# The end of a graph layer with experts: orders written out, expert numbers loaded singly, rows normalised earlier

**Profiler page.** The page is one execution under the profiler, slowest core; times in us unless marked ns, Lnnn a source line. Parts: engine busy times, 40 slices in busy tenths (PEclk is TensorE's granted clock), DMA queues, the critical chain, the costliest instruction groups (busy, mean ns, idle before and its releaser), DMA issues.

```text
span 762.1 us, 18809 instructions
## 1 busy us (share of the span) xinstructions
PE 713.3 (94%) x4791; PEld 629.4 (83%) x4791; DVE 642.4 (84%) x3101; ACT 480.1 (63%) x1506; POOL 444.4 (58%) x525
## 2 busy tenths in 40 slices
PE   4999999999999999999999999999999999758773
PEld 3888887789899998898998999999999999637663
DVE  4899999988889889988889889988988888747653
ACT  2567777666666666666666666666667666544551
POOL 4325555546666666656657666666666656555563
PEclk9999999999999999999999999999999999887998
DMA  9524444534443344444444443444444332343430
GB/s 270 141 81 133 126 138 148 161 119 134 153 136 119 122 149 154 147 148 153 133 135 145 148 124 114 133 148 148 142 141 140 100 99 84 109 154 90 134 104 1
DMA packets 92987, 100.15 MB, mean 131 GB/s; under 512 B 10379, under 2 KB 85192, under 8 KB 92882
## 3 DMA queue, kind: packets, MB, share of 16 engines
q1 hardware_dynamic: 76996, 65.96, 29.3%
q0 software_dynamic: 13008, 30.07, 10.8%
q10 hardware_dynamic: 2880, 2.92, 1.4%
HBM read 49.92 MB, written 54.72 MB: 137 GB/s over the span
## 4 chain that ended last, share of the span: by engine, by line
PE 86%; DVE 6%; issue 3%; ACT 1%; another core or an unknown queue 1%; DMA 1%; POOL 0%; POOLq 0%; DVEq 0%; ACTq 0%
PE ps_z12a L1204 11%; PE ps_z12b L1204 11%; PE ps_lgb L1204 9%; PE ps_z0a L1204 9%; PE ps_z0b L1204 8%; PE ps_lga L1302 6%; PE ps_z0b L1309 4%; PE ps_z0a L1309 4%; PE ps_z12b L1266 4%; PE ps_xt L1238 3%; PE ps_xt L1232 3%; PE ps_lgb L1340 3%; PE ps_z12a L1266 3%; PE ps_t L1290 2%; PE ps_t L1255 2%
## 5 line engine op out<-in xcount | busy, mean ns | idle before, releaser
L533 POOL DMA_INDIRECT out<-lent,tok x143 | 145.5, 1017 | 164.5 <-DVE lent L1159 150.2
L516 POOL DMA_INDIRECT rowbuf<-rows,idx x128 | 129.5, 1012 | 55.1 <-issue 30.1
L584 ACT CAST xth<-ps_xt 128x256 fp32r<-128x256 f32 x128 | 47.7, 373 | 110.9 <-PE ps_xt L1238 106.8
L481 POOL TENSOR_SCALAR x<-xin,nm,r 128x256 f32<-128x256 f32 x128 | 85.0, 664 | 26.0 <-PE ps_xt L1238 20.0
L1302 PEld LDWEIGHTS ps_lga<-swc,xft 128*128 128x128 f32 x512 | 76.8, 191 | 13.6 <-ACT xft L587 2.9
L657 ACT ACTIVATE x<-rin 128x256 f32<-128x256 f32 x143 | 86.9, 608 | 0.0
L600 ACT ACTIVATE od<-rows,oc,oa 128x256 f32<-128x256 f32 x128 | 77.1, 602 | 0.2 <-issue 0.2
L477 POOL TENSOR_TENSOR r<-ve,mhalf 128x4 f32<-128x4 f32 x32 | 33.2, 1036 | 62.4 <-ACT ve L630 62.1
L778 DVE TENSOR_TENSOR xtl<-ps_xt,xth 128x256 fp32r<-128x256 f32 x128 | 53.9, 421 | 18.4 <-ACT xft L587 16.4
L1302 PE MATMUL ps_lga<-swc,xft 128*128 128x16 f32 x512 | 66.2, 243 | 2.4 <-ACT xft L587 2.4
L613 ACT ACTIVATE e<-ps_t,svs 128x128 f32<-128x128 f32 x128 | 47.0, 367 | 20.8 <-PE ps_t L1290 18.9
(11 more groups left out here) (207 smaller groups left out, 2374.2 us busy)
## 6 DMA issues: line engine op xcount, KB each, us to landing
rin<-rowbuf SPq DMA_DIRECT2D x143, 130.0 KB
xin<-in_x SPq DMA_DIRECT2D x32, 512.0 KB, 4.1
out<-od SPq DMA_DIRECT2D x32, 512.0 KB
ain<-in_adj SPq DMA_DIRECT2D x32, 256.0 KB, 4.7
ewr<-in_ewT SPq DMA_DIRECT2D x16, 256.0 KB, 2.7
out<-lent,tok POOLq DMA_INDIRECT x143
rowbuf<-rin ACTq DMA_DIRECT2D x1, 2080.0 KB, 11.1
rowbuf<-rows,idx POOLq DMA_INDIRECT x128
```

What stands on the lines that cost most here:

```text
L481: pool.tensor_scalar(x0[:, g % 2, :], xin[:, g % BODY, :], nm1[:, q, g % G:g % G + 1], r1[:, q, g % G:g % G + 1], ALU.add, ALU.mult).then_ ...
L516: pool.indirect_dma_start(out=rowbuf, out_offset=bass.IndirectOffsetOnAxis(ap=idx[:, i:i + 1], axis=0), in_=rows[:, r, :], in_offset=None, ...
L533: pool.indirect_dma_start(out=out.rearrange("g n d -> (g n) d"), out_offset=bass.IndirectOffsetOnAxis(ap=tok[:, i % RY:i % RY + 1], axis=0 ...
```

**Starting point.**

- time, median of 3 runs (lowest to highest): 758.02 us (756.58 to 758.36)
- the profiled execution: its own time, its span: 763.86 us, 762.1 us
- busy: PE, DVE, ACT, POOL: 713.3, 642.4, 480.1, 444.4 us
- PE busy and granted clock, 40 to 560 us: 518.00 of 520 us, 1.00
- 640 to 660 us: 17.73 of 20 us, 1.00
- 660 to 680 us: 13.79 of 20 us, 0.83
- 680 to 700 us: 13.95 of 20 us, 0.66
- 700 to 720 us: 15.52 of 20 us, 1.00
- 720 to 740 us: 15.72 of 20 us, 1.00

**Reference program.**

```python
Xw = X @ Wv + bv
e = leaky_relu((Xw @ aw[:d, 0])[:, None, :] + (Xw @ aw[d:, 0])[:, :, None] + ab[0], 0.2)
alpha = A * exp(e);  T = alpha / (sum(alpha, -1) + 1e-12)
H = sum over k of (Xk @ Wk[k] + bk[k]),  Xk = T @ Xk;   gnn = relu(H)
...
probs = softmax(xf @ switch_w.T + switch_b);  routes = argmax(probs)
pos = place of the token among those of its expert;  keep = pos < capacity     # int(1.2 * 16384 / 16)
y = expert_w[routes] @ xf + expert_b[routes]
ffn = where(keep, y, xf) * max(probs)
...
x = x + gnn(layernorm(x), adj)
x = x + ffn(layernorm(x))
```

**Change tried.** After the first slot past the graphs, each engine's remaining work is written out in an order of its own, where before all engines went on by slots. TensorE loads four expert numbers at once for woven tiles and one for each later tile, with no check at run time; the address is given as an expression at each product, not kept in registers. ScalarE normalises three tiles ahead instead of two. SyncE reads row numbers four at a time.

```diff
 SyncE
-            def load_tile(i):
-                if i >= RI:
-                    sp.wait_ge(b_fin, i - RI + 1)
-                first = sp.value_load(tab_row[0:1, i:i + 1], min_val=0, max_val=TOP)
-                sp.dma_start(rin[:, i % RI, :], rowbuf[bass.ds(first, P, E), :]).then_inc(d_row[i % RI], 16)
+            def load_tiles(i, m):
+                _, firsts = nc.values_load_multi_w_load_instructions(
+                    tab_row[0:1, i:i + m], [mybir.EngineType.SP], min_val=0, max_val=TOP)
+                for i, first in zip(range(i, i + m), firsts):
+                    if i >= RI:
+                        sp.wait_ge(b_fin, i - RI + 1)
+                    sp.dma_start(rin[:, i % RI, :], rowbuf[bass.ds(first, P, E), :]).then_inc(d_row[i % RI], 16)
...
+            load_step(NG - 2)
+            load_step(NG - 1)
+            store(NG - 1)
 ScalarE
-                if i + 2 < NT:
-                    norm(i + 2)
+                if i + 3 < NT:
+                    norm(i + 3)
...
+            turned_rows(IT, BODY - 2)
+            norm(WOVEN)
+            norm(WOVEN + 1)
+            turned_rows(IT, BODY - 1)
+            row_moments(IT, G31)
+            high(WOVEN)
+            default_rows(IT, OUT_LEFT - IT * BODY)
+            norm(WOVEN + 2)
+            high(WOVEN + 1)
+            exponentials(IT, G31)
+            norm(WOVEN + 3)
+            for g in range(OUT_LEFT + 1, G31 + IT * BODY):
+                default_rows(IT, g - IT * BODY)
+            for i in range(WOVEN + 1, NT):
+                tile(i)
+                g = G31 + IT * BODY + i - WOVEN - 1
+                if g < B:
+                    default_rows(IT, g - IT * BODY)
 GpSimd
+            for g in range(OUT_LEFT - IT * BODY, G30):
+                row_scatter(IT, g)
+            tokens(IT, G30)
+            row_scatter(IT, G30)
+            row_factors(IT, G31)
+            for g in range(G30 + 1, G31):
+                row_scatter(IT, g)
+            tokens(IT, G31)
+            for g in range(G31, BODY):
+                row_scatter(IT, g)
+            for i in range(WOVEN - 1, NT):
                 scatter(i)
 VectorE (the last step and the last tiles' table; the routing of the last batch lies between, call by call)
+            finish(WOVEN - 1)
...
+            row_of_token(IT, G31)
+            finish(WOVEN + 1)
+            last_step(NG - 1)
+            for i in range(WOVEN + 2, NT):
                 tile(i)
+                if i < WOVEN + 8:
+                    last_tiles(i - WOVEN - 2)
 TensorE
-            def expert_of(i):
+            def experts_of(i, m):
                 pe.wait_ge(s_tab, step_of(i))
-                e = pe.value_load(tab_exp[0:1, i:i + 1], min_val=0, max_val=E - 1)
-                at[i] = [pe.snap(e * EW + t * D) for t in range(KT)], pe.snap(e * D)
+                _, at_i = nc.values_load_multi_w_load_instructions(
+                    tab_exp[0:1, i:i + m], [mybir.EngineType.PE], min_val=0, max_val=E - 1,
+                    skip_runtime_bounds_check_because="VectorE makes each entry by an AND with E - 1")
+                for j in range(m):
+                    at[i + j] = at_i[j]
...
-            w, bias = at.pop(i)
+            e = at.pop(i)
...
                 for part, t in PARTS:
                     ts = slice(t * P, (t + 1) * P)
-                    product(y, part, xth[:, c, ts], xtl[:, c, ts], ewh_f[:, bass.ds(w[t], D)],
-                            ewl_f[:, bass.ds(w[t], D)], start=(part == 0 and t == 0))
-                    if ahead is not None and (part, t) == (0, 1):
-                        expert_of(ahead)
+                    w = bass.ds(e * EW + t * D, D)
+                    product(y, part, xth[:, c, ts], xtl[:, c, ts], ewh_f[:, w], ewl_f[:, w],
+                            start=(part == 0 and t == 0))
+                    if WOVEN - 1 <= i < NT - 1 and i + 1 not in at and (part, t) == PARTS[1]:
+                        experts_of(i + 1, 1)
...
+            logits(IT, BODY - 2)
+            turned_rows(IT, BODY - 1)
+            turn(WOVEN)
+            turn(WOVEN + 1)
+            logits(IT, BODY - 1)
+            tile(WOVEN)
+            tile(WOVEN + 1)
+            for i in range(WOVEN + 2, NT):
                 tile(i)
```

More of the change, by code:

```diff
@@ L35 @@
 LAG_TILE = 16
-REST = 2
 def graph_then_experts(nc, x, adj, WvT, bv, aw, ab, Wk, bk, swT, sb_, ewT, eb, out):
@@ L333, in woven @@
             return i if 0 <= i < WOVEN else None
-        def tailed(it, k):
-            i = it * BODY + k - (B + 1 + REST) + WOVEN
-            return i if i >= WOVEN else None
+        IT, G30, G31 = PASSES - 1, BODY - 2 * G, BODY - G
+        OUT_LEFT = B - LAG_OUT + 1
         fill = rin[:, RI - 1, :]
@@ L416, in load_step @@
                     sp.wait_ge(s_tab, c - FIRST_STEP + 1)
-                    for i in range((c - FIRST_STEP) * G, (c - FIRST_STEP + 1) * G):
-                        load_tile(i)
-            for c in range(NG + 3):
+                    load_tiles((c - FIRST_STEP) * G, G)
+            for c in range(NG + 1):
                 if c >= 3:
@@ L433, in _ @@
                     load_biases()
-                if 2 <= c < NG + 2:
+                if c >= 2:
                     store(c - 2)
+            load_step(NG - 2)
+            load_step(NG - 1)
+            store(NG - 1)
             sp.wait_ge(s_tab, NG - FIRST_STEP + 1)
-            for i in range(STEPPED, NT):
-                load_tile(i)
+            for i in range(STEPPED, NT, G):
+                load_tiles(i, min(G, NT - i))
             for par in range(2):
@@ L490, in slot_fn @@
                 if g % G == 0 and valid(it, g):
[L492 to L495, removed]
+                    row_factors(it, g)
                 g = k - LAG_OUT
                 if valid(it, g):
-                    r = g % BODY
-                    b2 = g // G % 2
-                    i = b2 * G + g % G
                     if it * BODY + g == 0:
@@ L504, in slot_fn @@
                     if g % G == 0:
[L505 to L523, removed]
+                        tokens(it, g)
@@ new lines, in slot_fn, with row_factors, tokens @@
+                    row_scatter(it, g)
+            def row_factors(it, g):
+                r = g % BODY
+                pool.wait_ge(s_ve2, bat(it, g) + 1)
+                pool.tensor_tensor(rows[:, r:r + G, RSTD], ve2[:, g // G % 2, :], mhalf[:],
+                                   ALU.pow).then_inc(s_r2, 1)
+            def tokens(it, g):
+                r = g % BODY
+                pool.wait_ge(s_slot, bat(it, g) + 1)
+                if bat(it, g) > 0:
+                    pool.wait_ge(s_tok, bat(it, g))
+                    alone(pool)
+                    rp = (r - G) % BODY
+                    pool.tensor_scalar(rows[:, r:r + G, TOKEN], rows[:, rp:rp + G, TOKEN],
+                                       float(G * P), None, ALU.add).then_inc(s_tok, 1)
+                pool.wait_ge(s_tok, bat(it, g) + 1)
+                alone(pool)
@@ L525, in scatter, with row_scatter @@
+            def row_scatter(it, g):
+                r = g % BODY
+                i = g // G % 2 * G + g % G
+                pool.indirect_dma_start(
+                    out=rowbuf, out_offset=bass.IndirectOffsetOnAxis(ap=idx[:, i:i + 1], axis=0),
+                    in_=rows[:, r, :], in_offset=None, bounds_check=last_row, oob_is_err=False,
+                ).then_inc(d_scat[r // G], 16)
             def scatter(i):
@@ L558, in _ @@
             pool.wait_ge(s_pc, 12)
-            phase_a(pool, slot_fn, -LEAD_X0, LAG_OUT)
-            for i in range(WOVEN + LAG_OUT - REST - 2, NT):
+            phase_a(pool, slot_fn, -LEAD_X0, 1)
+            for g in range(OUT_LEFT - IT * BODY, G30):
[9 more added lines that the diff above has]
+            for i in range(WOVEN - 1, NT):
                 scatter(i)
@@ L585, in slot_fn @@
                 if valid(it, gx):
-                    act.wait_ge(s_xft, it * BODY + gx + 1)
-                    act.copy(xft[:], ps_xt[:, D:2 * D]).then_inc(s_xfe, 1)
+                    turned_rows(it, gx)
                 g = k - 1
@@ L593, in slot_fn @@
                 if valid(it, go):
[L595 to L601, removed]
+                    default_rows(it, go)
                 if valid(it, g):
@@ L619, in slot_fn @@
                 if g % G == 0 and valid(it, g):
[L620 to L623, removed]
+                    row_moments(it, g)
                 g = k + LEAD_STATS - G
@@ L632, in slot_fn @@
                 if g % G == 0 and valid(it, g):
-                    act.wait_ge(s_df, bat(it, g) + 1)
-                    act.activation(ex[:], df[:], ACT.Exp).then_inc(s_ex, 1)
+                    exponentials(it, g)
                 m = piece_at(it, k + 1)
@@ L642, in slot_fn, with turned_rows, default_rows, row_moments @@
                     norm(i)
[L643 to L650, removed]
+            def turned_rows(it, g):
+                act.wait_ge(s_xft, it * BODY + g + 1)
```

(219 more changed lines are left out.)

**Forecast.** TensorE was taken as busy almost without a gap up to about 655 us, the change acting on the last 100 us, where TensorE's issue gaps and waits cost time: 758 - 7 - 4 = 747 us, between 736 and 757.

**Effect.** New time over old: 0.9839, so faster.

The kernel after takes 745.34 us (median of 4 runs, 744.52 to 745.9), the kernel before beside it 757.44 us (756.58 to 758.36): a ratio of 0.9839, 95% interval 0.9825 to 0.9852, about 12 us less. The profiled execution of after took 744.91 us, with a span of 743.2 us.

The account below looks back on a forecast made before the run.

Parts of the forecast that it names:

- second term: Passage from graphs to tiles: half of the waits of 2.70 and 5.40 us come back, about 4 us.
- The first step: Steady tail, 46 tiles left when the graphs end: half of the 0.33 us issue gap goes, about 7 us.
- the slower way that was feared: Tail: address arithmetic before each of seven products doubles the gap, adding 46 x 0.33 us, some 772 us; slower 0.11.
- "No difference" from the stage of the graphs: Up to about 655 us: TensorE busy almost without a gap, only a few number loads reordered, no difference expected.
- The second step: Passage from graphs to tiles: written-out orders and earlier normalisation bring back half of two waits, about 4 us.
- The clock: Passage: TensorE's granted clock is 0.66 from 680 to 700 us; little of it was expected to come back.
- Normalising a tile earlier: Passage: with the orders written out, it was to help bring back half of the waits, within the about 4 us.

**Why the prediction was right.**

The time is 745.34 us (forecast 747, range 736 to 757), and the kernel is faster by 1.6%, as forecast. The main cause is the run-time check of the expert number on TensorE's queue: with it alone taken away from the kernel before, the time fell from 758.3 to 749.6 us, 8.7 us of the 12; put back in the tail alone of the kernel after, it cost 5.8 us. The rest, about 3 to 3.6 us, is the written-out end. That the sum of 7 and 4 us came so near the 12 measured is in part luck: its second term rested on waits that one execution had and another did not, and a gain of about 2 us where none was expected made up for what was missing.

Stages are told apart by the profiled executions: the graphs, from VectorE's first residual sum (a graph's result added to its input) to its last; the passage, from there to the finish of tile 113; and the steady tail, 29 tiles from there to the finish of tile 142.

- The first step said that dropping the check and the four kept addresses closes half of the 0.33 us gap on each of the 46 tail tiles, for about 7 us. The place and the mechanism were right, the share too low: a steady tile went from 1.61 to 1.38 us, and TensorE's idle time before its third product from 0.33 to 0.05 us a tile. The check accounts for 0.15 us of the tile: its removal alone took it from 1.61 to 1.46 us, and putting it back in the kernel after took it from 1.38 to 1.53 us. The other 0.08 us came from normalising three tiles ahead: with two ahead the kernel after has a tile of 1.46 us.
- One reason within that step was wrong: the four addresses were no cost that could go. The trace of before shows the register operations at the products already, two of 46 ns and two of 32 ns a tile, and after has the same. With that, the slower way that was feared, addresses worked out anew at each product, could not come: what the source says of kept registers is not what TensorE's queue ran, and the rows of that queue would have told it.
- "No difference" from the stage of the graphs failed. From the first residual sum to the last it took 632.3 and 633.5 us in two profiles of before, and 630.6 to 631.0 us in all six kernels whose woven tiles load their numbers without a check. That is about 2 us, though TensorE looks fully busy there (518 of 520 us), and it is most of what the check's removal saved beyond the 5.8 us of the tail. The kernel that differs from before in the check alone is among the six, with 630.9 us; but each has one profile, and the two of before lie 1.2 us apart, so the size is rough.
- The second step took half of two waits of 2.70 and 5.40 us, where the graphs end, for about 4 us. Its size was close by luck, its ground false. The waits were in the first profile alone: a second profile of the unchanged kernel has none of them. What the written-out end shortened is the way of the last batch's rows to device memory: their four scatters took 9.6 us while they alternated with those of finished tiles, and 4.9 us one after another. Three profiles with the end by slots show ScalarE waiting 3.9 to 5.0 us for those rows, and none with the end written out does. That this order alone makes the 3 to 3.6 us is argued from there; no run changed it by itself. The warning was in the table: the profiled execution stood 5.8 us above the median, so it held some time that the kernel does not usually take.
- The clock was rightly expected to give back little: it is granted at 0.62 in one stretch of 20 us after, at 0.83 and 0.66 in two before.
- Normalising a tile earlier was counted as a help in the passage. It is the reverse: it shortens a steady tile by 0.08 us, 2.4 us over 29 tiles, and costs 1.9 us in the passage, where ScalarE stands 1.8 us before rows that have not landed while ready work waits behind. The whole kernel gained 0.5 us from it, within the noise; with that one call moved behind the ready work, the passage took 1.5 us less.
- Reading row numbers by fours was not tried alone. With it and the third tile ahead added, but the end by slots, the kernel took 749.58 us; with the check alone taken away, 749.6 us.

Why the tile ahead helps the steady tail is argued from the order on TensorE, not shown: no run took the wait away by itself. The turn of tile i + 2, which waits for its normalisation, stands ahead of the next tile's products and of the load among them. Normalised later, it holds the queue, and the load of 300 ns starts later. With two ahead (the kernel before without the check) a normalisation ends at 712.62 us and its turn's weights load at 712.73; with three ahead (after) one ends at 712.16 and its turn's weights load at 713.53. The idle time before the third product shows about half of the 0.08 us; where the rest lies is open. The Trainium skill ("Perfetto Trace Analysis", Sequencer Loop) says that a sequencer pushes engine instructions into a queue and runs control instructions itself. The trace agrees: load and check together take 0.47 us, and TensorE lost 0.33 us to them, so part of them ran while queued products were still at work.

**What to carry to other kernels.**

On an engine that sets the end, look at the control rows of its queue as well as at its busy time: a check of 0.17 us a tile was worth more here (8.7 us) than a new order of all engines (3 to 3.6 us). An operation that is moved ahead must not come ahead of work that is ready, or it gives back at one wait what it saves later, as the normalisation did (2.4 us saved, 1.9 us given back). Before a wait is used in a sum, compare the profiled execution's time with the median, and see whether a second profile has the wait too.

**What the runs showed of the hardware.**

In the steady tail the range check of one register on TensorE's queue takes 151 + 18 ns, the load of the number from on-chip memory 300 ns (median), and one address operation 32 or 46 ns, the same in every profile that shows them. Of the check, almost its whole duration came back in the time of a tile (0.15 of 0.17 us); without it, the load of 300 ns left TensorE idle before the third product for 0.1 us a tile or less. And one execution of two of the same kernel held two standstills of ScalarE and VectorE, 2.70 and 5.40 us; no record names what ended them, but SyncE's control instructions were irregular in that execution alone (a register move of 29 ns took up to 727).
